# A fused four-layer kernel on one core: expert matmuls in 64-row pairs, VectorE spread copies, a folded group norm and a pooling in halves

**Profiler page.** The page is one execution under the profiler, slowest core; times in us unless marked ns, Lnnn a source line. Parts: engine busy times, 40 slices in busy tenths (PEclk is TensorE's granted clock), DMA queues, the critical chain, the costliest instruction groups (busy, mean ns, idle before and its releaser), DMA issues.

```text
span 407.7 us, 11988 instructions
## 1 busy us (share of the span) xinstructions
PE 281.6 (69%) x3329; PEld 221.9 (54%) x3329; DVE 254.8 (63%) x2317; ACT 214.8 (53%) x1185; POOL 17.4 (4%) x29
## 2 busy tenths in 40 slices
PE   8898899997765666666666666666666665566663
PEld 3564468535655555555555555555555555555553
DVE  3885655624566666666666666666666666666665
ACT  2996453466655554555455544555555545555552
POOL 4006000022000000000000000000000000000000
PEclk9999996999655555555555555555555555555555
DMA  7600000000000000000000000000000000000000
GB/s 274 247 2 0 2 1 2 0 0 0 3 2 1 0 0 0 0 0 0 0 0 0 0 0 0 0 0 0 0 0 0 0 0 0 0 0 0 0 0 13
DMA packets 2972, 5.57 MB, mean 14 GB/s; under 512 B 1424, under 2 KB 1680, under 8 KB 2960
## 3 DMA queue, kind: packets, MB, share of 16 engines
q1 hardware_dynamic: 2672, 5.06, 3.4%
q10 hardware_dynamic: 288, 0.37, 0.3%
HBM read 5.29 MB, written 0.13 MB: 13 GB/s over the span
## 4 chain that ended last, share of the span: by engine, by line
ACT 39%; PE 36%; DVE 15%; issue 10%; POOL 1%; DVEq 0%; ACTq 0%; POOLq 0%
ACT bank L405 21%; PE bank L708 18%; ACT gi L393 11%; DVE ha L998 6%; DVE terms_a L998 5%; ACT bank L395 4%; PE bank L416 3%; PE bank L470 1%; PE bank L631 1%; PE bank L458 1%; PE bank L593 1%; PE bank L646 1%; PE bank L606 1%; PE bank L485 1%; PE bank L597 1%
## 5 line engine op out<-in xcount | busy, mean ns | idle before, releaser
L708 PE MATMUL bank<-ha,vparts 128*128 128x1 f16 x1536 | 96.0, 169 | 110.4 <-DVE ha L998 110.4
L708 PEld LDWEIGHTS bank<-ha,vparts 128*128 128x128 f16 x1536 | 75.3, 107 | 133.2 <-DVE ha L998 133.2
L393 ACT ACTIVATE gi<-bank 128x1 f32<-128x1 f32 x256 | 43.8, 171 | 145.3 <-PE bank L708 145.3
L405 ACT ACTIVATE bank<-bank,hc,gi 128x2 f32<-128x2 f32 x256 | 83.4, 326 | 0.0
L995 DVE TENSOR_SCALAR go<-go 128x1 f32<-128x1 f32 x256 | 39.4, 154 | 66.4 <-ACT go L399 66.4
L708 PE MATMUL bank<-hb,vparts 128*128 128x1 f16 x768 | 76.8, 166 | 0.0
L708 PEld LDWEIGHTS bank<-hb,vparts 128*128 128x128 f16 x768 | 60.9, 104 | 0.0
L998 DVE CUSTOM_DVE_ANT_0 terms_a<-bank,go 128x3 f32<-128x3 f32 x256 | 41.2, 161 | 29.2 <-ACT bank L405 0.2
L704 PE MATMUL bank<-x,w5s 128*128 (+1 forms) x198 | 56.6, 361 | 0.1
L513 PE MATMUL bank<-ones,w5s 128*128 128x8 f32 x198 | 55.9, 357 | 0.0
L1004 DVE SCALAR_TENSOR_TENSOR cell<-bank,gi,hc 128x1 f32<-128x1 f32 x256 | 54.7, 214 | 0.0
(11 more groups left out here) (210 smaller groups left out, 282.0 us busy)
## 6 DMA issues: line engine op xcount, KB each, us to landing
rel<-in_positions SPq DMA_DIRECT2D x4, 352.0 KB, 5.6
w3s<-in_w SPq DMA_DIRECT2D x1, 772.0 KB, 9.6
ltr<-in_later SPq DMA_DIRECT2D x1, 709.0 KB, 7.5
w2s<-in_w SPq DMA_DIRECT2D x1, 640.0 KB, 8.5
w5s<-in_w SPq DMA_DIRECT2D x1, 576.0 KB, 10.5
w0s<-in_w ACTq DMA_DIRECT2D x1, 336.0 KB, 3.9
w1s<-in_w SPq DMA_DIRECT2D x1, 256.0 KB, 7.7
w4s<-in_w SPq DMA_DIRECT2D x1, 192.0 KB, 10.5
```

What stands on the lines that cost most here:

```text
L393: act.activation(gi[:], bank[pre + 1][:, at:at + 1], ACT.Sigmoid, scale=1.0 / PRE)
L405: act.activation(tc_ends, gt.broadcast_to([P, 2]), ACT.Tanh, scale=gi[:], bias=hc[:]).then_inc(on("tanh_c"), 1)
L708: return mm(bank[3 * parity + k][:, at:at + 1], vparts[:, part, k], h, start=False, stop=False, skip_group_check=True)
```

**Timings so far.**

| what | figure |
|---|---|
| time, median of three | 409.05 us |
| profiled execution: its own time, its span | 409.49 us, 407.7 us |
| group norm, dilated attention: 30 to 57 us, 57 to 76.5 us, granted TensorE clock | 1.00, 0.82 |
| experts, 76.5 to 95.8 us: TensorE, VectorE, ScalarE busy; clock | 17.20, 8.36, 11.90 us; 1.00 |
| fourth and fifth norm and pooling, 95.8 to 104.4 us: the same; clock | 7.59, 4.49, 6.54 us; 0.99 |
| recurrence, 124 to 407 us: the same; clock | 175.62, 184.13, 143.15 us; 0.50 |
| one gelu; one table load on ScalarE; a 128x512 spread copy on ScalarE | 0.69, 1.28, 0.60 us |
| the `stt` that weights one expert's output | 0.44 us |
| first gelu starts | 81.19 us |

**Reference program.**

```python
xn = (xg - mean) * rsqrt(var + 1e-3); xn = xn * gamma + beta            # group norm, 8 groups of channels
for d in (1, 2, 3):                                                      # dilated attention, windows of 3 tokens
    q, k, v = split(x @ Wqkv[d]); attn = softmax(q . window(k, d)); out += attn . window(v, d)
probs = softmax(x @ gate_w + gate_b); cw = the two largest of 8, else 0  # mixture of experts, hidden 128
acc = sum_e cw[e] * (gelu(x @ W1[e] + b1[e]) @ W2[e] + b2[e])
e = tanh(H @ fc_w.T + fc_b) . score_w                                    # causal pooling over the 2 batches
y = causal softmax(e)-weighted mean of H
for t in range(256):                                                     # recurrence over tokens
    i, f, o = sigmoid(x[t] @ U + h @ V + b); g = tanh(...); c = h*c + i*g; h = o*tanh(c)
```

**Patch.** The group norm works its statistics on the normalised values before the affine of the layer norm and folds that affine into one scale and one shift. Two of the three value projections of the dilated attention stand between the logit matmuls. `x3` loses its zero-padded copies, so the gate is two matmuls with a block-diagonal weight and each up is two matmuls of 64 rows into two banks. VectorE copies the spread weights. The pooling runs in halves, and the squares of the fifth norm are made by VectorE.

```diff
+        banks = [ctx.enter_context(nc.psum_tensor(f"banks{i}", [P, 2, 512], F32)) for i in range(4)]
+        bank = [banks[i // 2][:, i % 2] for i in range(8)]
-        up_bank, spread_bank = (bank[0], bank[1], bank[5]), bank[2]
+        up_pair, spread_bank = (banks[0], banks[3]), bank[2]
 # TensorE, dilated attention
                 pe.wait_ge(on("qk"), n + 1)
+                if n == 3:
+                    values_in(0)
+                if n == 6:
+                    values_in(1)
                 for h in range(HALVES):
                     m = mm(bank[1][...], qk[:, n // 3, n % 3, h * P:(h + 1) * P], c("eighths"), start=True, stop=True)
-            for d in range(3):
-                mm(v2_bank[d][:, 0:N], cols(w2s, W2, f"v{d}"), x2[:], start=True, stop=True).then_inc(on("qkv2_mm"), 1)
-            keep_clock(bank[2], 3)
+            values_in(2)
+            keep_clock(bank[2], 2)
 # TensorE, experts
             for h in range(HALVES):
-                pe.wait_ge(on("x3"), (h + 1) * B)
-                for b in range(B):
-                    m = mm(bank[2][:, u * E:(u + 1) * E], x3[:, b, h * P:(h + 1) * P], cols(w3s, W3, "gate"), ...)
+                pe.wait_ge(on("x3"), h + 1)
+                m = mm(bank[2][:, h * B * E:(h + 1) * B * E], x3[:, half[h]], cols(w3s, W3, "gate"), ...)
             def up(e):
-                if e >= 3:
-                    pe.wait_ge(on("gelu"), e - 2)
-                mm(up_bank[e % 3][:], cols(w3s, W3, "up")[:, e * HID:(e + 1) * HID], x3[:].rearrange("p b n -> p (b n)"), ...)
+                if e >= 2:
+                    pe.wait_ge(on("gelu"), e - 1)
+                for b in range(B):
+                    r = slice(b * C, (b + 1) * C)
+                    m = mm(up_pair[e % 2][:, b, 0:N], cols(w3s, W3, "up")[r, e * HID:(e + 1) * HID], x3[r, :], ...)
-            for e in range(3):
-                up(e)
-            up(3)
+            up(0)
+            up(1)
+            up(2)
             down(0)
...
-            up(4)
+            up(3)
             down(1)
...
             for k in range(1, E // 2):
-                up(k + 4)
+                up(k + 3)
                 down(k + 1)
                 spread_weights(k)
+            up(7)
             for e in range(5, E):
+                if e == 6:
+                    pe.wait_ge(on("spread"), E // 2)
                 down(e)
 # TensorE, pooling (ScalarE and VectorE take halves likewise)
-            mm(bank[2][:, 0:N], cols(w4s, W4, "fc"), x4[:], ...)
-            mm(bank[4][:, 0:N], c("dup0"), x4[:], start=True, stop=True)
-            mm(bank[5][:, 0:N], c("diff"), x4[:], ...)
-            mm(bank[3][:, 0:N], sdf[:], qt4[:], ...)
-            keep_clock(bank[1], 3)
+            for h in range(HALVES):
+                mm(bank[4 + h][:, 0:P], cols(w4s, W4, "fc"), x4[:, half[h]], ...)
+            for h in range(HALVES):
+                mm(bank[6 + h][:, 0:P], c("dup0"), x4[:, half[h]], ...)
+                mm(bank[6 + h][:, P:2 * P], c("diff"), x4[:, half[h]], ...)
+                mm(bank[4 + h][:, 0:P], sdf[:], qt4[:, half[h]], ...)
+            keep_clock(bank[1], 2)
 # ScalarE: spread_copy leaves its loop, root(5) makes no squares
 # VectorE, norms
+                    if n == 5:
+                        tt(sq[:, half[h]], dif[:, half[h]], dif[:, half[h]], ALU.mult).then_inc(on("squares"), 1)
-                    if n == 3:
-                        for b in range(B):
-                            tt(dst[r, b, half[h]], dif[r, half[h]], norm_bank[n][h][r, 0:P], ALU.mult)...
+                    tt(dst[:, half[h]], dif[:, half[h]], norm_bank[n][h][:, 0:P], ALU.mult).then_inc(on(done), 1)
 # VectorE, group norm
-            ts(t0[:], lno[:], v("lng"), v("lnb"), ALU.mult, ALU.add).then_inc(on("t0"), 1)
-            link(dve.bn_stats(st6[:], t0[:]))
+            link(dve.bn_stats(st6[:], lno[:]))
+            ts(gst[:, 0:1], st2[:, 0:1], v("lng"), v("lnb"), ALU.mult, ALU.add)...
+            ts(st2[:, 1:2], st2[:, 1:2], v("lng"), v("lng"), ALU.mult, ALU.mult)...
...
-            link(ts(lno[:], t0[:], gtm[:, 6:7], gtm[:, 4:5], ALU.subtract, ALU.mult))
-            ts(xn[:], lno[:], v("beta"), None, ALU.add).then_inc(on("xn"), 1)
+            ts(xn[:], lno[:], gtm[:, 4:5], gtm[:, 7:8], ALU.mult, ALU.add).then_inc(on("xn"), 1)
 # VectorE, experts
+            def spread_copy(k):
+                dve.wait_ge(on("cw_mm"), k + 1)
+                dve.tensor_copy(spread[:, 2 * k:2 * k + 2].rearrange("p e n -> p (e n)"), spread_bank[:])...
+            spread_copy(0)
             for e in range(E):
                 if e % 2 == 0:
+                    if e // 2 + 1 < E // 2:
+                        spread_copy(e // 2 + 1)
                     dve.wait_ge(on("spread"), e // 2 + 1)
```

More of the change, by code:

```diff
@@ L52 @@
 W2 = {f"{n}{d}": P for d in range(3) for n in "qkv"} | dict(proj=P)
-W3 = dict(gate=E, up=E * HID, down=E * C)
+W3 = dict(gate=B * E, up=E * HID, down=E * C)
 W4 = dict(fc=P, s0=P, s1=P)
@@ L86, in on @@
             return semaphores[name]
-        bank = [ctx.enter_context(nc.psum_tensor(f"bank{i}", [P, 512], F32)) for i in range(8)]
+        banks = [ctx.enter_context(nc.psum_tensor(f"banks{i}", [P, 2, 512], F32)) for i in range(4)]
+        bank = [banks[i // 2][:, i % 2] for i in range(8)]
         xtm = sb("xtm", [P, HALVES, B, C])
@@ L130, in build @@
         lno = sb("lno", [P, N])
-        t0 = sb("t0", [P, N])
         st6, st2, gst, gtm = sb("st6", [P, 6]), sb("st2", [P, 2]), sb("gst", [P, 2]), sb("gtm", [P, 8])
@@ L153, in build @@
         t2 = sb("t2", [P, N])
-        x3 = sb("x3", [P, B, N])
+        x3 = sb("x3", [P, N])
         lg, lg2, eg, pg3, cw = (sb(n, [P, 4, E]) for n in ("lg", "lg2", "eg", "pg3", "cw"))
@@ L192, in build @@
         half = [slice(h * P, (h + 1) * P) for h in range(HALVES)]
-        up_bank, spread_bank = (bank[0], bank[1], bank[5]), bank[2]
-        down_to = [bank[k][:, at:at + N] for k, at in ((3, 0), (3, N), (4, 0), (4, N), (6, 0), (6, N), (7, 0), (5, 0))]
+        up_pair, spread_bank = (banks[0], banks[3]), bank[2]
+        down_to = [bank[k][:, at:at + N] for k, at in ((3, 0), (3, N), (4, 0), (4, N), (5, 0), (5, N), (2, 0), (7, 0))]
         v2_bank = (bank[6], bank[7], bank[0])
@@ L227, in _ @@
             pool.memset(x5[:], 0.0).then_inc(on("x5_zero"), 1)
-            pool.memset(x3[:], 0.0).then_inc(on("x3_zero"), 1)
             pool.memset(ones[:], 1.0).then_inc(on("ones_set"), 1)
@@ L321, in root @@
                 for h in range(HALVES):
+                    if n == 5:
+                        break
                     act.wait_ge(on("dif_mm"), first + h + 1)
@@ L364, in gelu @@
                 act.wait_ge(on("up_mm"), e + 1)
[L365 to L370, removed]
+                act.activation(hg[:, e].rearrange("p (b n) -> p b n", b=B), up_pair[e % 2][:, :, 0:N], ACT.Gelu,
+                               bias=v(f"b1_{e}")).then_inc(on("gelu"), 1)
             for e in range(E):
                 gelu(e)
-                if e >= E // 2:
-                    spread_copy(e - E // 2)
             root(4)
             ask_table(ACT.Sigmoid)
[L379 to L382, removed]
+            for h in range(HALVES):
+                act.wait_ge(on("fc_mm"), h + 1)
+                act.activation(qt4[:, half[h]], bank[4 + h][:, 0:P], ACT.Tanh, bias=v("fcb")).then_inc(on("qt4"), 1)
+            for h in range(HALVES):
+                act.wait_ge(on("score_mm"), h + 1)
+                act.activation(wsig[:, half[h]], bank[4 + h][:, 0:P], ACT.Sigmoid).then_inc(on("wsig"), 1)
             root(5)
@@ L587, in _, with values_in @@
                 mm(bank[3 + d][:, 0:N], cols(w2s, W2, f"q{d}"), x2[:], start=True, stop=True).then_inc(on("qkv2_mm"), 1)
+            def values_in(d):
+                mm(v2_bank[d][:, 0:N], cols(w2s, W2, f"v{d}"), x2[:], start=True, stop=True).then_inc(on("qkv2_mm"), 1)
             pe.wait_ge(on("k2_ready"), 2)
@@ L620, in _ @@
             for h in range(HALVES):
-                pe.wait_ge(on("x3"), (h + 1) * B)
-                for b in range(B):
-                    u = h * B + b
-                    m = mm(bank[2][:, u * E:(u + 1) * E], x3[:, b, h * P:(h + 1) * P], cols(w3s, W3, "gate"),
-                           start=True, stop=True)
+                pe.wait_ge(on("x3"), h + 1)
+                m = mm(bank[2][:, h * B * E:(h + 1) * B * E], x3[:, half[h]], cols(w3s, W3, "gate"), start=True, stop=True)
             m.then_inc(on("gate_mm"), 1)
             def up(e):
-                if e >= 3:
-                    pe.wait_ge(on("gelu"), e - 2)
-                mm(up_bank[e % 3][:], cols(w3s, W3, "up")[:, e * HID:(e + 1) * HID], x3[:].rearrange("p b n -> p (b n)"),
-                   start=True, stop=True).then_inc(on("up_mm"), 1)
+                if e >= 2:
+                    pe.wait_ge(on("gelu"), e - 1)
+                for b in range(B):
+                    r = slice(b * C, (b + 1) * C)
```

(74 more changed lines are left out.)

**Effect.** The kernel needs nearly the same time, 0.45% less.

The changed kernel took 408.17 us against 409.64 us (medians of 22 executions each); the ratio is 0.9955, with an interval of 0.9938 to 0.9971. It is faster, by about a third of what was forecast, and it lies outside the forecast range of 402.4 to 407.0 us. Its executions run from 405.82 to 417.49 us, those of the kernel before from 408.24 to 411.51 us.

A forecast was written before the change was run, and what follows sets the result against it. With the recurrence untouched, gains lie between 40 and 104 us, where TensorE's program order mostly sets the pace. Terms sum to -5.4 us, half a microsecond is left for the clock: 404.2 us, range 402.4 to 407.0 us.

The forecast's parts named there:

- the forecast's four terms: Between 40 and 104 us: experts -3.6, value projections -0.8, group norm -0.5, pooling -0.5 us; sum -5.4 us.
- The clock: Experts' stage: half a microsecond left for the clock, as TensorE idles about 2 us before the first gelu ends, without blanks.
- the strongest way to a slower kernel: Clock low for the rest of the experts' stage, rounds 2.8 us, experts lose 4 us: 411 us; slower, chance 0.06.
- The experts: Experts' stage: shorter rounds and an earlier start, with an allowance for GpSimd's adds and VectorE's copies: -3.6 us.
- The x3 and gate: Before the experts' loop: two whole copies and half the gate matmuls start routing and first gelu 0.9 us sooner.
- The rounds: Experts' loop: up, down and spread fall from 1.95 to about 1.4 us; over five to six rounds, 2.7 us.
- a row of four products in 1.14 us: Profile row of eight 64-row instructions, four products of 256 columns; one up of two products should cost about 0.5 us.
- The moved value projections: Dilated attention: two projections delay the logits some 0.9 us, but the weights' turning no longer queues behind all three: -0.8 us.
- The group norm: Group norm: loses the 0.41 us affine and one full-width step, gains small dependent ones: -0.5 us.
- The pooling: Pooling in halves, with squares that no longer wait for a table load: -0.5 us, the least certain term.

**Why the prediction was wrong.**

The main cause: TensorE now has little to do until the first gelu is done, and in many executions its granted clock falls from 1.00 to 0.50 (2.4 to 1.2 GHz) around that wait, so that a round of up, down and spread takes 2.74 us in place of 1.54 us. Two things thin its work there: an up is half as long, and with two pairs of banks only two ups go ahead of the first gelu, 1.06 us of work, where three buffers let three go ahead, 2.82 us. In an execution of 408.40 us the lower level lasted from 78.1 to about 85.0 us, and third norm and experts took 19.42 us against 19.95 us before; with nine blank matmuls put into the wait before the third up the clock held, the stage took 17.58 us and the kernel 406.12 us, which lies inside the forecast range. With the wait filled (two kernels, 15 executions) none took over 408.54 us; with it open 13 of 32 took over 412 us, counting the changed kernel and the new experts alone in the old kernel, where the kernel before never exceeded 411.51 us.

The clock is the largest single part of the miss and not all of it. In the execution of 408.40 us the four changed stages gave 1.2 us where the forecast's four terms gave 5.4 us. Of the 4.2 us that are missing, 1.84 us (19.42 against 17.58 us) are the clock among the experts, for which the forecast allowed 0.5 us; the other 2.3 us are terms that were sized too large.

- **The clock.** The prediction saw that TensorE would idle about 2 us before the first gelu ends, and allowed half a microsecond for it; that is the step that failed first. It also named a fall of the clock, with rounds of 2.8 us, as the strongest way to a slower kernel, and gave being slower a chance of 0.06. The mechanism and its price were right and the weight was wrong: it is not a rare case but shapes the median, and executions of one kernel now differ by 11.7 us (405.82 to 417.49 us; before 408.24 to 411.51 us). In the kernel before, the first three ups had kept TensorE busy from 78.79 to 81.6 us, past the start of the first gelu at 81.19 us; that this is what held the clock there is argued from the blanks that do the same, not shown on that kernel.
- **The experts, -3.6 us forecast, -2.4 us at the high level.** The x3 and gate gave the forecast 0.9 us. The rounds gave 1.4 us, not 2.7. A round at the high level is 1.54 us, not 1.4, since an up among downs costs 0.63 us. The forecast took about 0.5 us for it from a row of four products in 1.14 us, half of which is 0.57 us. There are four full rounds, not five to six, so they save 4 x 0.42 = 1.7 us. And with two pairs of banks in place of three buffers, one more up (0.63 us) has to follow the first down; against that the up that opens the chain is 0.49 us shorter. 1.7 - 0.63 + 0.49 = 1.5 us, near the 1.4 us seen. The Trainium skill, in "TensorEngine Tiling (Array Packing)", section Theoretical Speedup, gives up to twice the speed where the small dimension is at most 64; here 1.05 us became 0.63 us, 1.7 times, and 0.53 us each, twice, where two ups follow one another. VectorE's copies, 0.69 us in place of ScalarE's 0.60, did not set the end: GpSimd's adds still close the chain, as before.
- **The moved value projections, -0.8 us forecast, -0.03 to -0.4 us at an equal clock.** With the change the dilated attention took 16.37 to 18.81 us in six profiles, and before 17.56 us. The difference goes with how long the clock stays low there, from about 3.4 us (16.37 us) to 10 us (18.81 us): it fell while the thin logit matmuls ran or just behind them, moved values or not. Where the mean granted clock from 57 to 76 us was 0.82, as in the kernel before, four profiles with the moved values took 17.18 to 17.53 us; where it was 0.91, the stretch took 16.37 us with the moved values and 16.46 us without. The forecast took the queue behind the values for the limit and did not ask why those values ran at half speed, 0.92 us each where they take 0.54 us at the high level.
- **The group norm, -0.5 us forecast, -0.28 us.** The mechanism was right. The affine's 0.41 us and one full-width step went, but the three small steps that scale the statistics, 0.69 us in the chain, replaced two of 0.29 us, and one more small step of 0.14 us makes the shift.
- **The pooling, -0.5 us forecast, -0.03 us.** TensorE's program order runs the same products in halves, so the last score ends no sooner (5.74 against 5.79 us after the fourth norm began). Fewer blanks bring the fifth norm 0.26 us forward; copy and square on VectorE, 0.60 us in the place of ScalarE's 0.29 us square, and the products of both halves, which TensorE does before it starts the recurrence, give it back.
- **Together**: with the gap filled and the clock high among the experts, -0.28, -0.37, -2.31 and -0.02 us (group norm, dilated attention, experts, pooling) are -3.0 us in an execution of 407.11 us with blanks in the wait and in the third norm, whose dilated attention had 7 us of low clock. The forecast of 404.2 us was out of reach even so.

What stays open: the gap alone does not explain every fall. In the execution of 408.40 us the clock fell at 78.1 us, while the first two ups ran and before the wait; with the old experts put back into the changed kernel it fell at 79.4 us, in the gate ahead of the first up (one profile, 412.62 us). These falls came 3.8 and 3.7 us after the third norm began, and in the kernel with only the wait filled the blanks start 4.4 us after it, so they can't have prevented a fall as early as these; whether one happened in its executions that were not profiled, and ended sooner, is not shown. Four blanks in the third norm alone left one of seven executions at 412.0 us, too few to price that part. That the clock of the filled kernel stays up among the experts is seen in two profiles; of the other executions only the time and the mean granted clock of the whole execution are on record, 0.614 to 0.624 in the 15 with the wait filled and 0.596 to 0.612 in the 13 that took over 412 us.

**What to carry to other kernels.**

When a change makes TensorE's work shorter ahead of a wait that another engine sets, look at what TensorE does in that wait: the time that was saved turns into idleness, and the clock may take back more than the change gave (17.58 us for this stage became 24.46 us in the worst profile, 19.95 us before the change). Fill the wait with blank matmuls in the same edit (nine here, for 2 us of median), and judge by many executions, not by one. A shorter round is worth its saving times the rounds on the chain, less what a smaller number of buffers puts back onto it.

**What the runs showed of the hardware.**

- The lower level outlasts its cause. It was seen from about 82.6 to 99.7 us with TensorE busy all through 84 to 96 us, with the new experts alone from about 81.7 to 105.6 us, and in another execution for 6.8 us only. The Trainium skill, in "TensorE: Matmul & The Clock Gate", section The HAM clock gate, says that activity releases the throttle and that the moment varies between runs of one kernel. That it varies, these traces agree: in two executions of the same kernel the clock came back at 85.0 and at 99.7 us. Activity alone did not release it in the second of them, where TensorE was busy from 84 to 96 us at 0.50 throughout.
- The same sequence of thin work lost its clock for 17.1 us in one execution and for 6.8 us in another, so one profile does not tell what a kernel does: the first profile showed this stage 4.5 us longer than before, the second 0.5 us shorter.
- Two ups of two 64-row products took 1.06 us one behind the other, and 0.63 us each between downs, whose matmuls use another shape of the array (128*64 in their rows, the ups 64*128). That the change of shape costs the 0.1 us is argued, not shown.
